# Starting twenty tiles of a mixture of experts before the last tokens are placed: a fused two-layer kernel on one Trainium2 core

## The chip, the cores and the metric

The kernel runs on one core of one Trainium2 chip. The metric is the device time of one execution in microseconds. The kernel before was timed three times; each time and the median are in the table below. One more execution was profiled, and every row of the trace is from that one. The engines are named as the profile names them: PE is TensorE (PEld its weight loads), DVE VectorE, ACT ScalarE, POOL GpSimd, and SP the queue of SyncE, which issues most of the loads.

## The reference, cut to what matters

Two layers, each of cross attention and a mixture of experts, on x of 2 x 2048 tokens by 512, with a context of 2 x 77 keys:

```python
x = x + L0_xattn(layernorm(x), ctx, ctx)     # 16 heads of 32, softmax over the keys, biases
x = x + L0_ffn(layernorm(x))                 # 8 experts, hidden 256, exact gelu
x = x + L1_xattn(layernorm(x), ctx, ctx)     # the same with transposed weights (and a mask of zeros)
x = x + L1_ffn(layernorm(x))                 # 8 experts, 128 wide, silu(x @ Wu) * (x @ Wv)

# both mixtures:
logits = x @ gate                            # 8 per token
topv, topi = top_k(logits, 2)
w = softmax(topv)                            # over the two chosen
out = sum over k of w[k] * expert[topi[k]](x)
```

The kernel computes a token only in the two experts that were chosen for it.

## The kernel before, in words

The 4096 tokens are 32 tiles of 128, in groups of four (ST), which makes eight steps (NS) of a software pipeline per layer. In step t an engine does the scores, softmax, probabilities and values of group t, the projection, residual, second normalisation and routing of group t-1, and early work (loads, first normalisation, queries) for later groups. Step NS (8) has only the later half: the last group's residuals, normalisation and routing. The order of an engine's instructions is written out by hand in its function `step` inside `attention`; the engines wait for each other by named semaphores. Every float32 product is made of three passes on TensorE over a high part of each operand and its remainder (the "low" part, made by a subtraction); so each expert weight has to be split into high and low: ScalarE copies the high part (`weights_high`), DVE (`up_low`) or GpSimd (`down_low`) subtracts it from the raw weight.

Routing of a group of four tiles: `router` and `logits` (TensorE, copied by ScalarE into `lg`); `choose` on DVE, which finds the best two of eight by reductions, comparisons and products, 13 short instructions that depend on each other, and writes the one-hot `hot` and the `gap` of the two logits; `ranks` on TensorE, prefix sums of `hot`; `place` on DVE, which adds each expert's running `base` and gets a slot number for each token and choice; `scatter` on GpSimd, which writes the tile's rows (x, its normalised form and the weights) by indirect DMA into `first_slots` and `second_slots` in DRAM, at the slot of the first and of the second choice, eight indirect DMAs in a group. The scatters of a group stand on GpSimd's queue one step after its placing; those of the last group come in an extra step NS+1.

After the last group is placed, DVE makes the tables (`route`, `tables`): from the counts of the experts, for each of 78 slot tiles of 128 rows (39 for the first choices, PHASE, then 39 for the second), its expert (`eid`), its first row (`row_u`) and how many of its rows are to be written `away` because they belong to nobody. Then the loop over slot tiles begins (`slots`, `experts`, unrolled by UN = 8, in a ring of XB = 4 buffers): SP loads a tile of rows and the partial result (`load_tokens`, `load_part`), TensorE transposes it, multiplies by the up weights, transposes the hidden activations, multiplies by the down weights; DVE and ScalarE split what lies between; DVE weighs and adds, GpSimd stores the result by indirect DMA. The first choices store `half_results`, the second ones add to them and store x after the layer, or the output. SP's `experts` waits for both tables, for the padding and for all scatters before the first load, and loads the next layer's context there; TensorE's waits for both expert tables and for all low parts of the weights.

The weights of experts 0 to 3 (EARLY = 4) are loaded during the attention, those of 4 to 7 in step 8, into buffers that the attention has left. ScalarE splits experts 0 and 1 at the end of step 7, 2 and 3 in step 8 and the others after it; DVE's `up_low` runs for experts 0 to 3 behind each residual of step 8 and for the others in `route`; GpSimd's `down_low` runs for three experts in step 8 and for five after the last scatter.

The slot buffers in DRAM have unwritten rows at the end of each expert's region; `fill_padding` writes finite numbers into the first 128 rows of each region ahead of any scatter, once, by six DMAs of rows of 2 KB or less that SP issues at the start of step 0. Together these are 8.58 MB, computed from the shapes. The loops of SP, TensorE and DVE over groups of eight slot tiles are `slot_loop`: a first group written out, a loop, the group in which the choices change written out, a loop, and a last group.

## Time and profile before

| what | us |
|---|---|
| median of three runs | 1748.6 |
| the three runs | 1748.60, 1745.08, 1749.54 |
| the profiled execution | 1750.72 |
| its span in the trace | 1748.9 |
| TensorE busy in it | 1430.8 (82%) |
| DVE busy | 1124.8 (64%) |
| ScalarE busy | 757.5 (43%) |
| GpSimd busy | 708.9 (41%) |
| mean granted clock of TensorE, as a share of full speed | 0.901 |

Busy time is summed over the span; it says how full an engine is, not that it sets the end. The span leaves out what lies around the trace, here 1.8 us of the profiled execution. The layers follow each other: the attention of layer 0 fills the trace up to about 623, its slot tiles up to about 900, the attention of layer 1 up to about 1500, and its slot tiles the rest.

### The profile page before, as it was taken

What the parts mean: (1) busy time and instruction counts of PE and PEld (TensorE: products, weight loads), DVE (VectorE), ACT (ScalarE), POOL (GpSimd) and SP (SyncE); (2) the same over time, 40 slices, a digit from 0 to 9 for tenths busy, and PEclk for the clock granted to TensorE, in tenths of its full rate; (3) what the DMA queues carried; (4) which work ended last, traced back from release to release, by engine and by line L of the source; (5) the groups of instructions that cost most, each with busy time, mean ns of one, the idle gap of its engine ahead of it and who ended that gap; (6) DMA issues with size and microseconds to landing.
All of it is one profiled execution on the core that took longest, in us unless ns stands there. A gap on an engine that the chain in (4) does not pass through costs nothing. (4 is left out here: it accounts for less than half of the span.)

```text
span 1748.9 us, 32604 instructions
## 1 busy us (share of the span) xinstructions
PE 1430.8 (82%) x8880; PEld 1261.9 (72%) x8881; DVE 1124.8 (64%) x2266; ACT 757.5 (43%) x1804; POOL 708.9 (41%) x851
## 2 busy tenths in 40 slices
PE   4439898998997279999994698898999974799896
PEld 2338787887886279989973687777888863688785
DVE  6247778777874535545565676787778755566565
ACT  2224454445434333333331665665576553333332
POOL 4023456445643632222233333464365345333233
PEclk7669999999997689999995899999899976899998
DMA  3421122312232567767750112223123244688685
GB/s 127 160 84 49 43 103 97 122 61 87 98 121 117 223 216 222 222 186 212 224 186 26 29 52 77 75 99 120 42 97 121 71 158 147 209 265 262 207 260 178
DMA packets 107721, 238.63 MB, mean 136 GB/s; under 512 B 21789, under 2 KB 21917, under 8 KB 106560
## 3 DMA queue, kind: packets, MB, share of 16 engines
q1 hardware_dynamic: 80544, 151.72, 29.1%
q0 software_dynamic: 27072, 85.62, 12.7%
q8 instruction: 52, 0.85, 0.2%
q14 instruction: 53, 0.43, 0.1%
HBM read 151.82 MB, written 101.50 MB: 145 GB/s over the span
## 5 line engine op out<-in xcount | busy, mean ns | idle before, releaser
L764 PEld LDWEIGHTS pA<-split 128*128 128x128 f32 x1872 | 246.3, 193 | 37.3 <-issue 27.7
L764 PE MATMUL pA<-split 128*128 x1872 | 257.8, 288 | 13.0 <-DVE split L1374 11.6
L1374 DVE TENSOR_TENSOR split<-pA,split 128x512 fp32r<-128x512 f32 x156 | 108.0, 692 | 188.5 <-ACT split L1008 188.3
L789 PE MATMUL pW<-split 128*128 x702 | 202.8, 416 | 0.0
L645 PE MATMUL pW<-split 128*128 128x512 f32 x768 | 199.5, 412 | 2.8 <-DVE split L1167 2.8
L606 PE MATMUL pW<-split 128*128 128x512 f32 x768 | 191.0, 399 | 6.8 <-DVE split L1193 6.7
L1496 POOL TENSOR_SCALAR veps<-mv 128x1 f32<-128x1 f32 x128 | 33.6, 262 | 379.4 <-DVE mv L1111 323.8
L1528 POOL TENSOR_TENSOR plain<-plain,rden 128x1232 f32<-128x1232 f32 x64 | 144.2, 2254 | 81.0 <-DVE rden L1147 80.2
L645 PEld LDWEIGHTS pW<-split 128*128 128x128 f32 x768 | 147.1, 198 | 33.1 <-DVE split L1167 3.6
L595 PE MATMUL pA<-split 128*128 128x308 f32 x768 | 139.9, 334 | 37.4 <-DVE split L1173 27.1
L606 PEld LDWEIGHTS pW<-split 128*128 128x128 f32 x768 | 144.0, 192 | 35.4 <-DVE split L1193 8.0
L674 PE MATMUL pW<-split 103*128 103x256 f32 (+1 forms) x1152 | 161.0, 304 | 5.6 <-DVE split L1183 5.5
L674 PEld LDWEIGHTS pW<-split 103*128 103x128 f32 (+1 forms) x1152 | 157.6, 213 | 6.5 <-DVE split L1183 6.4
L1183 DVE TENSOR_TENSOR split<-pA,split 103x512 fp32r<-103x512 f32 (+1 forms) x192 | 120.5, 683 | 57.1 <-ACT split L894 56.8
L1600 POOL DMA_INDIRECT half_results<-plain,to_row x78 | 75.9, 973 | 199.0 <-DVE plain L1401 196.2
L595 PEld LDWEIGHTS pA<-split 128*128 128x128 f32 x768 | 121.5, 207 | 45.1 <-DVE split L1173 24.1
L751 PE MATMUL pA<-ident,plain 128*128 128x128 f32 x624 | 96.7, 280 | 56.1 <-POOL split L1585 48.2
L860 ACT ACTIVATE plain<-plain,less_mx 128x77 f32<-128x77 f32 x512 | 131.4, 347 | 12.9 <-DVE less_mx L1132 12.9
L789 PEld LDWEIGHTS pW<-split 128*128 128x128 f32 x702 | 121.8, 191 | 18.5 <-issue 0.5
L659 PE MATMUL pA<-ident,plain 128*103 128x128 f32 (+1 forms) x768 | 105.7, 292 | 34.0 <-DVE split L1183 27.4
L913 ACT ACTIVATE plain<-plain,shift,rstd 128x512 f32<-128x512 f32 x64 | 52.0, 812 | 183.0 <-POOL shift L1500 182.9
L894 ACT ACTIVATE split<-pA 103x512 fp32r<-103x512 f32 (+1 forms) x192 | 100.3, 594 | 58.2 <-PE pA L659 58.2
(141 smaller groups left out, 2559.5 us busy)
## 6 DMA issues: line engine op xcount, KB each, us to landing
plain<-first_slots SPq DMA_DIRECT2D x78, 272.0 KB
plain<-half_results SPq DMA_DIRECT2D x78, 264.0 KB
plain<-first_slots SPq DMA_DIRECT2D x78, 256.0 KB
plain<-second_slots SPq DMA_DIRECT2D x78, 256.0 KB
plain<-x SPq DMA_DIRECT2D x64, 256.0 KB, 3.0
plain<-x_after_layer SPq DMA_DIRECT2D x64, 256.0 KB, 2.9
raw_ups<-L_up SPq DMA_DIRECT2D x16, 512.0 KB, 7.3
first_slots<-x SPq DMA_DIRECT2D x2, 2048.0 KB
```

The lines of the kernel that those rows point to most:

```text
L595: mm = pe.matmul(pA[:, g, 0:GK], qT[a][:, g, j * P:(j + 1) * P], kbd[b][:, row, g, :], start=(i == 0), stop=(i == 2))
L606: mm = pe.matmul(bank[:, :], oT[a][:, k, j * P:(j + 1) * P], wo[b][:, k, :], start=(k == 0 and i == 0), stop=(k == KD - 1 and i == 2))
L645: mm = pe.matmul(bank[:, :], wq[a][:, k, m * P:(m + 1) * P], xT[b][:, k, :], start=(k == 0 and i == 0), stop=(k == KD - 1 and i == 2))
L659: mm = pe.transpose(pA[0:b - a, c, g * P:(g + 1) * P], prob[:, j, g * GK + a:g * GK + b], ident[:, :])
L674: mm = pe.matmul(bank[:, 0:2 * P], vbd[a][0:r, of, g, c, :], pT[b][0:r, g, c, :], start=(c == 0 and i == 0), stop=(c == NCH - 1 and i == 2))
L764: mm = pe.matmul(bank, xgT[u % 2][a][:, k, :], w_up[b][:, bass.ds(e * (KD * HID) + k * HID, HID)], start=(k == 0 and i == 0), stop=(k == K ...
L789: mm = pe.matmul(pW[2 + u % 2][:, :], hT[u % 2][a][:, k, :], w_dn[:, bass.ds(e * (2 * nk * D) + (b * nk + k) * D, D)], start=(k == 0 and i ...
L860: last = act.activation(prob[:, j, c], prob[:, j, c], ACT.Exp, bias=less_mx[:, j % 2, h:h + 1])
L894: last = act.activation(pT[0][0:r, :, c, i * P:(i + 1) * P], pA[0:r, c, :].rearrange("p (g n) -> p g n", g=GROUPS), ACT.Copy)
L1183: last = dve.tensor_tensor(pT[1][0:r, :, c, i * P:(i + 1) * P], pA[0:r, c, :].rearrange("p (g n) -> p g n", g=GROUPS), f32(pT[0][0:r, :, c ...
L1374: dve.tensor_tensor(xgT[u % 2][1], pA[:, u % 2, :].rearrange("p (k n) -> p k n", k=KD), f32(xgT[u % 2][0]), ALU.subtract).then_inc(S["xg_l ...
L1528: pool.tensor_tensor(pr, pr, rden[:, i, :].unsqueeze(2).to_broadcast([P, HEADS, KEYS]), ALU.mult).then_inc(S["pn_ready"], 1)
```

## The change

Twenty slot tiles (SURE) of the first choices are known to be full once all groups but the last are placed: an expert has at least the whole tiles counted so far, and the count over the experts can't be less than 20. Their table is made in step 8 (`sure_tables`), and their loads wait for the scatters of all groups but the last. The counts used by these tiles are taken off (`used`) when the tables of the other 58 are made (`rest_...`), by DVE between the first eight slot tiles; SP waits for the padding, for the last group's scatters and for the rest of the table at slot tile 20, and loads the next context there. The splits of the expert weights move: experts 0 to 3 into step 7 and the beginning of step 8, expert 4 into step 8, 5 to 7 behind it, with other engines for some of the low parts. `choose` becomes `best_two`, two instructions of DVE per tile (the eight largest values in order, and their indices), for tiles 0 and 1 in the first half of the later loop over tiles and for 2 and 3 in the second half, and one comparison for the one-hot of the group. The padding becomes three DMAs of eight contiguous pieces each and is issued one step earlier. SP's and TensorE's loops over the first choices are written out. GpSimd's step 8 has its own order.

```diff
+SURE = (TOK - ST * P - E * (P - 1)) // P
...
-        def slot_loop(eng, step):
+        def slot_loop(eng, step, unrolled=False):
             step(0, UN, None)
-            with eng.Fori(1, PHASE // UN) as g:
-                step(g, UN, 0)
+            if unrolled:
+                for g in range(1, PHASE // UN):
+                    step(g, UN, None)
+            else:
+                with eng.Fori(1, PHASE // UN) as g:
+                    step(g, UN, 0)
...
# SP
                 for rows in (slot_d[0], slot_d[1], half_d):
-                    for at in range(0, rows.shape[1], D):
-                        n = min(D, rows.shape[1] - at)
-                        sp.dma_start(padding(rows)[:, :, at:at + n], some[:, :, 0:n]).then_inc(S["padded"], 16)
+                    n = P * rows.shape[1]
+                    sp.dma_start(rows.rearrange("(e r) d -> e (r d)", r=ROWS)[:, 0:n],
+                                 flat[0:E * n].rearrange("(e n) -> e n", n=n)).then_inc(S["padded"], 16)
...
-                        if l == 0:
-                            fill_padding()
...
+                    if isinstance(t, int) and t < 0 and l == 0:
+                        fill_padding()
...
                     for j in range(ST):
+                        if isinstance(t, int) and t == NS and j == 1:
+                            sp.wait_ge(S["ov_ready"], 2 * TILES * (l + 1))
+                            for e in range(EARLY, E):
+                                load_up(e)
+                        if isinstance(t, int) and t == NS and j == 2 and l == 0:
+                            load_down(E - 2)
+                            load_down(E - 1)
...
             def experts(l):
-                sp.wait_ge(S["rows_ready"], 2 * (l + 1))
-                sp.wait_ge(S["padded"], 16 * 6)
+                sp.wait_ge(S["pt_ready"], TILES * (l + 1))
+                sp.wait_ge(S["rows_ready"], 3 * l + 1)
                 for i in range(ST):
-                    sp.wait_ge(tb_free[i], 16 * (l + 1) + 32 * NS * (l + 1))
-                if l + 1 < LAYERS:
-                    load_context(l + 1)
+                    sp.wait_ge(tb_free[i], 16 * (l + 1) + 32 * (NS * (l + 1) - 1))
...
+                        if isinstance(j, int) and j == SURE:
+                            sp.wait_ge(S["padded"], 16 * 3)
+                            sp.wait_ge(S["rows_ready"], 3 * l + 2)
+                            for i in range(ST):
+                                sp.wait_ge(tb_free[i], 16 * (l + 1) + 32 * NS * (l + 1))
+                            if l + 1 < LAYERS:
+                                load_context(l + 1)
+                        if isinstance(j, int) and j == PHASE:
+                            sp.wait_ge(S["rows_ready"], 3 * l + 3)
...
# TensorE, experts
-                pe.wait_ge(S["eid_ready"], 2 * (l + 1))
-                pe.wait_ge(S["up_lo"], E * (l + 1))
-                pe.wait_ge(S["dn_lo"], E * (l + 1))
+                pe.wait_ge(S["eid_ready"], 3 * l + 1)
...
                         tokens(0, True)
                         tokens(1, True)
+                        pe.wait_ge(S["up_lo"], E * (l + 1))
+                        pe.wait_ge(S["dn_lo"], E * (l + 1))
...
# ScalarE, attention
-                        if isinstance(t, int) and t == NS and j in (1, 3):
-                            weights_high(l, 2 + j // 2)
...
+                    if isinstance(t, int) and t == NS:
+                        act.wait_ge(S["o_ready"], TILES * (l + 1))
+                        up_high(l, EARLY)
...
                                 probabilities(j)
+                            if isinstance(t, int) and t == NS - 1 and j in (1, 2):
+                                weights_high(l, 2 * j - 2)
...
                                 router(3)
+                            if isinstance(t, int) and t == NS and j == 0:
+                                down_high(l, EARLY)
...
                             values(0)
+                        if isinstance(t, int) and t == NS - 1 and h == 0:
+                            weights_high(l, 1)
...
                         exp_gap()
                     if isinstance(t, int) and t == NS - 1:
-                        weights_high(l, 0)
-                        weights_high(l, 1)
+                        weights_high(l, 3)
...
# DVE, attention
+                    def best_two(j):
+                        n = t - 1 + NS * l
+                        wait_apart(dve, S["lg_done"], 4 * (t - 1) + j + 1 + TILES * l)
+                        dve.max(top_v[:, j, :], lg[:, j, :]).then_inc(S["top_step"], 1)
+                        wait_apart(dve, S["top_step"], ST * n + j + 1)
+                        dve.max_index(top_i[:, j, :], top_v[:, j, :], lg[:, j, :]).then_inc(S["index_step"], 1)
                     def choose():
...
+                        wait_apart(dve, S["index_step"], ST * (t + NS * l))
+                        dve.tensor_tensor(hot[:, :, :, :], top_i[:, :, 0:2].unsqueeze(3).to_broadcast([P, ST, 2, E]),
+                                          iota[:, 0:E].unsqueeze(1).unsqueeze(1).to_broadcast([P, ST, 2, E]), ALU.is_equal
+                                          ).then_inc(S["hot_ready"], 1)
+                        dve.tensor_tensor(gap[:, :], top_v[:, :, 1], top_v[:, :, 0], ALU.subtract).then_inc(S["gap_ready"], 1)
...
                             residual(j)
-                        if isinstance(t, int) and t == NS:
-                            up_low(l, j)
+                        if isinstance(t, int) and t == NS and j == 0:
+                            down_low(l, 3)
+                        if isinstance(t, int) and t == NS and j == 1:
+                            sure_tables(l)
...
-                            if o and j == 2:
+                            if o and j in (0, 2):
+                                best_two(j)
+                                best_two(j + 1)
+                            if o and j == 3:
                                 choose()
+                            if isinstance(t, int) and t == NS - 1 and j == 2:
+                                up_low(l, 1)
+                                down_low(l, 1)
...
             def route(l):
-                up_low(l, EARLY)
-                tables(l)
-                for e in range(EARLY + 2, E):
+                for e in range(EARLY, E):
                     up_low(l, e)
+                down_low(l, E - 2)
+                down_low(l, E - 1)
...
# GpSimd, attention
+                    if isinstance(t, int) and t == NS:
+                        scatter(0)
+                        add_bias(0)
+                        scatter(1)
+                        add_bias(1)
+                        scatter(2)
+                        norm2(0)
+                        scatter(3)
+                        norm2(1)
+                        add_bias(2)
+                        norm2(2)
+                        add_bias(3)
+                        norm2(3)
+                        down_low(l, EARLY)
+                        down_low(l, EARLY + 1)
+                        return
...
-                for e in range(EARLY - 1, E):
-                    down_low(l, e)
                 slots(l)
```

Two more of DVE's splits in steps 7 and 8 (experts 0, 2 and the down part of 2) stand in the same manner behind the values. The 17 short instructions of `sure_tables` work on [128, 8] and [128, 20, 8] elements, and the 34 of the `rest_...` functions on [128, 16] and up to [128, 39, 8]; they are the steps of the old `tables` with the sure tiles taken off.

## Rows read from the trace of the kernel before

**Rows 1.** Waits of TensorE before each expert phase: us in total, times, longest.

```profile
PE pA L751 <- POOL split L1585: 26.8, 1, 26.8
PE pA L751 <- POOL split L1585: 21.4, 1, 21.4
```

**Rows 2.** Order in time, layer 0: start us, us, engine, line, operation [idle before].

```profile
590.21 0.18 ACT L874 ACTIVATE lg<-pW 128x8 f32<-128x8 f32 x1 [1.96 <-PE pW L635]
590.42 0.19 DVE L1220 TENSOR_REDUCE v<-lg 128x4 f32<-128x32 f32 x1 [5.99 <-ACT lg L874]
...
593.37 0.19 DVE L1224 TENSOR_TENSOR hot<-desc,best 128x32 bf16<-128x32 f32 x1
...
595.99 0.17 DVE L1252 CAST plain<-slot_f 128x4 uint32<-128x4 f32 x1
...
606.79 2.34 DVE L1362 TENSOR_TENSOR split<-raw_ups,split 128x1024 fp32r<-128x1024 f32 x2
607.58 12.94 POOL L1585 TENSOR_TENSOR split<-raw_downs,split 128x1024 fp32r<-128x1024 f32 x5
...
623.44 2.93 PE L764 MATMUL pA<-split 128*128 x12 [0.73 <-DVE split L1374]
```

**Rows 3.** Order in time, the same stretch of layer 1.

```profile
1472.08 0.18 ACT L874 ACTIVATE lg<-pW 128x8 f32<-128x8 f32 x1 [1.96 <-PE pW L635]
...
1499.92 2.92 PE L764 MATMUL pA<-split 128*128 x12 [0.73 <-DVE split L1374]
```

**Rows 4.** Order in time, residuals of tiles 2 and 3 in step 8.

```profile
575.83 0.69 DVE L1155 TENSOR_TENSOR plain<-pW,plain 128x512 f32<-128x512 f32 x1 [6.55 <-DMA second_slots<-plain,slot_u]
...
581.38 0.69 DVE L1155 TENSOR_TENSOR plain<-pW,plain 128x512 f32<-128x512 f32 x1 [2.74 <-DMA second_slots<-plain,slot_u]
...
1458.20 0.69 DVE L1155 TENSOR_TENSOR plain<-pW,plain 128x512 f32<-128x512 f32 x1 [7.40 <-DMA second_slots<-plain,slot_u]
```

**Rows 5.** Groups of instructions by shape, whole span: count | busy us, mean ns | idle before.

```profile
L1336 DVE TENSOR_TENSOR plain<-iota,starts 128x312 f32<-128x312 f32 x4 | 1.9, 474 | 0.1
L1362 DVE TENSOR_TENSOR split<-raw_ups,split 128x1024 fp32r<-128x1024 f32 x16 | 19.3, 1216 | 0.0
```

**Rows 6.** Order in time, the start of the kernel.

```profile
43.02 0.81 ACT L913 ACTIVATE plain<-plain,shift,rstd 128x512 f32<-128x512 f32 x1 [0.48 <-POOL shift L1500]
...
53.28 16.96 SPq L400 DMA_DIRECT2D first_slots<-x  x3
...
103.46 0.69 DVE L1109 BATCH_NORM_STATS2 st<-plain 128x6 f32<-128x512 f32 x1 [32.35 <-DMA plain<-x]
...
104.35 1.41 DVE L1132 TENSOR_REDUCE less_mx<-pA 128x16 f32<-128x1232 f32 x1
```

**Rows 7.** Order in time, DVE around the choice in steady steps.

```profile
418.65 1.85 DVE L1183 TENSOR_TENSOR split<-pA,split 103x512 fp32r<-103x512 f32 x3
...
1130.82 0.18 DVE L1220 TENSOR_REDUCE v<-lg 128x4 f32<-128x32 f32 x1
...
1133.94 1.88 DVE L1183 TENSOR_TENSOR split<-pA,split 103x512 fp32r<-103x512 f32 x3
```

**Rows 8.** Order in time, TensorE's up products at a group boundary of layer 1.

```profile
1542.36 1.69 PE L764 MATMUL pA<-split 128*128 x12
1546.57 1.69 PE L764 MATMUL pA<-split 128*128 x12 [1.27 <-DVE split L1374]
```

**Rows 9.** Stretches: us, busy (count) of PE, PEld, DVE, ACT, POOL, clock, DMA, GB/s.

```profile
53.28:104.35 51.07, 16.55 (x72) 13.23 (x70) 7.94 (x14) 5.87 (x10) 2.09 (x6) 0.67 0.52 184
5.00:15.00 10.00, 8.26 (x36) 7.21 (x37) 2.48 (x8) 5.72 (x15) 2.19 (x3) 1.00 0.95 372
90.00:95.00 5.00, 0.00 (x0) 0.00 (x0) 0.00 (x0) 0.00 (x0) 0.00 (x0) 0.50 0.52 198
650.00:700.00 50.00, 50.00 (x345) 46.18 (x345) 26.40 (x60) 18.02 (x44) 13.99 (x15) 1.00 0.74 221
1650.00:1700.00 50.00, 47.23 (x341) 42.21 (x340) 33.33 (x85) 17.50 (x52) 15.55 (x16) 1.00 0.83 262
```

More of the change, by code:

```diff
@@ new lines, in rest_steps @@
+            def rest_steps(l):
+                dve.scalar_tensor_tensor(out=picked[:, 0:2, :], in0=starts[:, :, :], scalar=-float(P), in1=count[:, :, :],
+                                         op0=ALU.mult, op1=ALU.subtract).then_inc(S["table_step"], 1)
+                link(dve.scalar_tensor_tensor(out=picked[:, 2:4, :], in0=used[:, :, :], scalar=float(P), in1=region[:, :, :],
+                                              op0=ALU.mult, op1=ALU.add), 1)
+                for k, of in ((0, first_of), (2, region_of)):
+                    dve.tensor_copy(of[:, :, 0:1], picked[:, k:k + 2, 0:1])
+                    link(dve.tensor_tensor(of[:, :, 1:E], picked[:, k:k + 2, 1:E], picked[:, k:k + 2, 0:E - 1], ALU.subtract))
```

180 lines of the change are left out of this document (109 added, 71 removed).

## The prediction, made before the changed kernel was run

> **What bounds the kernel now.** I read the mean of the runs first, then the waits, the chain of waits, the order in time around both expert phases, the times by shape, and stretches of the start and of the expert loops. The profiled execution took 1750.7 us with a span of 1748.9, 0.1% above the runs' median of 1748.6; the sum is made against 1750.7. In both layers TensorE stands still between its last router work and its first expert tile: the waits put 26.8 us in layer 0 and 21.4 us in layer 1 down to the vector of weight remainders that GpSimd makes [rows 1]. The order in time shows why. In layer 0 the last logits copy ends at 590.39; DVE chooses until 593.56 and places until 596.16; GpSimd scatters eight times and only from 607.58 to 620.52 splits five down weights; the first expert matmul starts at 623.44, 33.05 us after the logits [rows 2]. In layer 1 the same runs from 1472.26 to 1499.92, 27.66 us, with GpSimd's splits half as wide [rows 3]. One step earlier, DVE's residuals of tiles 2 and 3 wait on scatters that land late [rows 4]. At the start, DVE idles 32.35 us for a tile of x that is queued behind the padding [rows 6]. Elsewhere the two expert loops are close to TensorE's own pace [rows 9], and the attention steps pass through a serial stretch on DVE, in which the choice of experts lies [rows 7].
>
> **From logits to the first expert tile.** Removed from this path are GpSimd's eight scatters (about 11 us between 596.16 and 607.58), its five splits (12.94 us in layer 0) and the tables on DVE [rows 2]. What is left, counted from the last logits copy: for the last tile one largest-eight, its wait, one index search, the one-hot and the gap. The trace has neither operation. The nearest row is a reduction over 32 elements, 0.19 us, and a dependent step follows the last by 0.295 us (ten of them lie between 590.42 and 593.37) [rows 2]. I take 0.29 for the first and 0.4 for the search, which passes the row twice; with one-hot and gap 1.1 us where 3.15 were. Rank sums 0.4 and placing 2.15 stay [rows 2]: 3.65 us. Then DVE splits four up weights at 1.216 us each and two down weights: in layer 0 at the same 128x1024 size, six splits, 7.2 us; in layer 1 the down ones are half as wide, 0.6 each, 6.0 us [rows 5]. ScalarE's high halves take about 1 us each and stay ahead of it, as three experts are left to it after the gap; GpSimd's two down splits (12.94 / 5 = 2.6 us each [rows 2]) end about 6 us after the logits. One 0.7 us split of the first tile follows (TensorE's wait at 623.44 [rows 2]). Sum 11.55 in layer 0, 10.35 in layer 1: gains of 21.5 and 17.3 us. The scatters now start about 6 us after the logits and end by 17; the first stored result of the expert loop, queued behind them on GpSimd, is due about 18 to 20 us after the logits, so they stay hidden, but only just. If DVE's moved splits run beside GpSimd at the worst pace shown for two (2.34 us, the same 1.17 each [rows 2]) nothing changes; if each took GpSimd's 2.6, about 8 us per layer would be lost.
>
> **The last attention steps.** The weight work that moves into step 7 delays it: ScalarE's split of expert 1 (2.1 us) stands ahead of the third tile of probabilities, DVE's two splits ahead of the fourth, and the one-hot after it. I count 2.4 us in layer 0 and 1.35 in layer 1 until step 8 begins. There GpSimd scatters tiles 0 to 2 before the first normalisation, and loads of weights are issued up to 9 us earlier, ahead of the residual loads of tiles 2 and 3 on SP's queue. Following GpSimd's queue, residual 2 (575.83 before) comes at about 574.5, residual 3 (581.38) at about 579, and in layer 1 residual 2 (1458.20) at about 1454.5 [rows 4]. So the last logits are 2.6 us and 4.2 us earlier; bounds are nothing and the whole DMA wait (6.55 + 2.74, and 7.40). What is late next is GpSimd's normalisation of tile 3, then ScalarE, which splits expert 4's up weight during TensorE's transposes; if that load were late, the router would wait behind it on ScalarE. The first tables (17 short steps, about 4 us) fill DVE's wait for residual 2.
>
> **Steady steps.** Between the third and fourth tiles of probabilities DVE spends 3.12 us on the choice in layer 1, from 1130.82 to the next split at 1133.94 [rows 7], and the chain of waits runs through it. Four operations of two tiles remain there, 1.3 us; ScalarE's last queries of that step end only about then, so I count part of it; the one-hot and gap (0.35 us) come after. I take 0.75 us for each of six steps, 4.5 us. In layer 0 the pair for tiles 0 and 1 lands ahead of a split that starts at 418.65 with no idle time before it [rows 7]; that loses what the other pair gains: 0. Bounds: at one short step (0.16 us) per operation, 9 us gained over both layers; at the 0.48 us of a 312-element step [rows 5], 13 us lost.
>
> **Start.** The padding goes out after the second normalised tile, at about 44 instead of 53.28, but now two more tiles of x queue behind it. At its present length (50.2 us until the waiting tile is used) the first scores reach DVE 10.5 us after about 94, no sooner than the present 104.35; at a steady 198 GB/s for its 8.58 MB (computed from the code) 5 us sooner (6.9 for the padding, less some 2 for the two tiles) [rows 6, 9]. I take 2.5. The row speaks of a limit in the engines: a DMA share of 0.52 at 184 GB/s against 0.95 at 372 for the weights [rows 9], the same rate for each busy engine. The Trainium skill, "DMA: Bandwidth & Descriptors", section "Why a DMA increments its semaphore by 16 and not by 1", says that a DMA runs on the largest number of engines, up to 16, that divides the outermost size of both sides. The trace agrees (0.52 of 16); both forms here have an outermost 8, and by that rule this edit brings at most the 5 us.
>
> **Expert loops.** DVE takes in 34 table steps, some 10.0 us by the rows of the present tables (0.474 for 312 elements [rows 5], about 0.21 for the shortest with their wait), over eight tiles. Its idle time per tile is 1.64 us in layer 0 (345 matmuls in 50 us at 24 a tile: one tile every 3.47, and 26.40 busy) and 0.98 in layer 1 (341 at 20 a tile: 17 tiles, 33.33 busy) [rows 9]; the fourth tile takes 2.2. I charge 0 and 2.5 us; uncovered, 10 each. The context's 2.4 MB now load in the midst of layer 0's loop, a burst of 6.4 us at 372 GB/s [rows 9] against a lead of the partial results that I put at some 4 us, a little over one tile: 2.5 us, between 0 and 6.4. Without loops on SP and TensorE, layer 1's boundaries go: 4.21 us from 1542.36 to 1546.57 against some 2.79 between other tiles [rows 8], 1.4 at each of two and something less at entry and exit: 3 us gained, between 0 and 4; layer 0 shows no such step, so 0. The Trainium skill, "Runtime: NRT & Kernel Launch", section "Instruction fetch mechanics", holds that a taken branch can leave the prefetched window and wait for a fetch; layer 1's 4.21 us agrees, layer 0's even tiles do not; by the rule alone both layers would gain 3.
>
> **Sum.** Start -2.5, steady -4.5, layer 0 -2.6 - 21.5 + 2.5 = -21.6, layer 1 -4.2 - 17.3 + 2.5 - 3 = -22.0: -50.6, so 1750.7 - 50.6 = 1700.
>
> **Rivals.** *The padding stops being the limit* (0.12): if the long contiguous pieces ran at the weights' 372 GB/s, they would end after 23 us, near 67, and the start would gain about 24 instead of 2.5: 1679. For it: pieces of some 48 KB in place of 2 KB; against it: the full rate of each busy engine now. The "Bandwidth" section of the same page of the Trainium skill has larger transfers nearer the peak, which points this way; that is for loads spread over all engines. *Covers are missing* (0.20): the tables on DVE cost their 10 us in both layers, 17.5 more than charged, and the earlier logits (6.8) are lost to the burst of scatters and weights, the transfers for which the residuals wait already [rows 4]: 1724. *The head start is not had* (0.03): if the first tiles still waited for the last scatter to land, about 23 us after the logits, the gains are 10 and 4.7 instead of 38.8: 1724 too; against it, SP waits for one group less. *The largest-eight operations are dear* (0.04): eight of them in each of 16 steps on DVE's serial stretch. Without the choice the change gains 46.1 us, so at 0.36 us more than 0.29 each, 0.65 us, it is lost; at 0.8 us the time is about 1766. For it, two operations that no row shows; against it, 0.19 us for rows of 32 elements and 0.48 for 312. *As summed* (0.61): 1688 to 1714.
>
> **Range and chances.** The likeliest is 1700, its own range 1688 to 1714. Half of the fast-padding case and most of the covers case are taken in: 1682 to 1725. Changes within 0.3% (5 us) can't be told from none. Faster takes in all but the dear operations and a rest for several terms failing together: faster 0.93, same 0.03, slower 0.04.
>
> **What would show it.** Right: the wait of TensorE before the first expert tile falls from 26.8 and 21.4 us to about 8 to 10 and is ended by DVE; the first expert matmul comes about 11.5 and 10.4 us after the last logits copy; GpSimd's eight scatters lie beside the first expert tiles; the start still has an idle DVE of about 30 us. Wrong: an index search over 0.5 us; a share of DMA near 1 during the padding; gaps between the first 20 tiles ended by DVE or by partial results; the last logits later than 590 and 1472 less what the start gained.

## The result, and the profile after

The changed kernel takes 1694.7 us in the median of four runs (1692.25 to 1705.16) against 1746.8 for the kernel before (four runs, of which one was made beside these): a ratio of 0.9719, 95% interval 0.9669 to 0.9770, so 2.8% faster. The forecast was 1700. The profiled execution took 1695.2 us with a span of 1693.4, 55.5 us less span than before. The sum came out within 5 us of the forecast; several of its terms did not.

The page's summary of the changed kernel: span, then busy time of each engine.

```profile
span 1693.4 us, 32385 instructions
PE 1416.4 (84%) x8880; PEld 1242.2 (73%) x8881; DVE 1136.8 (67%) x2358; ACT 757.2 (45%) x1804; POOL 688.8 (41%) x841
```

TensorE does the same 8880 instructions in 14.4 us less, so part of the gain is a higher clock (mean granted clock 0.924 against 0.901). The rest is idle time. To see where it went, the two traces are cut at the same events: the last copy of a group's logits (ScalarE's `lg`), the first up product of an expert phase, and the up product of layer 0's last slot tile. First the kernel before: start us, us, engine, line, operation.

```profile
190.96 0.18 ACT L874 ACTIVATE lg<-pW 128x8 f32<-128x8 f32 x1
...
533.97 0.18 ACT L874 ACTIVATE lg<-pW 128x8 f32<-128x8 f32 x1
...
896.36 0.88 PE L764 MATMUL pA<-split 128*128 x6
...
1058.86 0.18 ACT L874 ACTIVATE lg<-pW 128x8 f32<-128x8 f32 x1
...
1416.61 0.18 ACT L874 ACTIVATE lg<-pW 128x8 f32<-128x8 f32 x1
```

The same events in the changed kernel.

```profile
183.53 0.18 ACT L886 ACTIVATE lg<-pW 128x8 f32<-128x8 f32 x1
...
523.63 0.19 ACT L886 ACTIVATE lg<-pW 128x8 f32<-128x8 f32 x1
...
577.24 0.18 ACT L886 ACTIVATE lg<-pW 128x8 f32<-128x8 f32 x1 [1.02 <-PE pW L645]
...
593.47 2.92 PE L772 MATMUL pA<-split 128*128 x12 [12.52 <-issue]
...
871.38 0.88 PE L772 MATMUL pA<-split 128*128 x6
...
1030.82 0.18 ACT L886 ACTIVATE lg<-pW 128x8 f32<-128x8 f32 x1
...
1381.13 0.19 ACT L886 ACTIVATE lg<-pW 128x8 f32<-128x8 f32 x1
...
1431.52 0.18 ACT L886 ACTIVATE lg<-pW 128x8 f32<-128x8 f32 x1 [1.45 <-PE pW L645]
...
1444.05 2.92 PE L772 MATMUL pA<-split 128*128 x12 [9.19 <-DVE split L1458]
```

With the ends of both layers' last logits and the first expert products from [rows 2, 3], the stretches between these events changed as follows (us; the forecast's terms beside them):

| stretch | forecast | measured |
|---|---|---|
| start, to the first group's logits | -2.5 | -7.4 |
| steady steps, layer 0 | 0 | -2.9 |
| last step, layer 0 | -2.6 | -2.6 |
| last logits to first expert product, layer 0 | -21.5 | -17.0 |
| expert loop, layer 0, to its last tile | +2.5 | +5.0 |
| from there to the first logits of layer 1 | 0 | -3.1 |
| steady steps, layer 1 | -4.5 | -7.4 |
| last step, layer 1 | -4.2 | -5.1 |
| last logits to first expert product, layer 1 | -17.3 | -15.3 |
| expert loop, layer 1 | -0.5 | +0.3 |
| sum | -50.6 | -55.5 |

The waits of TensorE that answer to [rows 1] are about half as long.

```profile
PE pA L772 <- issue: 12.5, 1, 12.5
PE pA L772 <- DVE split L1458: 9.2, 1, 9.2
```

The forecast was 8 to 10 us, ended by DVE. Layer 1's wait is that. Layer 0's is longer and ends on "issue", time in which the trace shows nothing that TensorE waited for. The order in time of the changed kernel's layer 0 shows two reasons.

```profile
576.30 2.34 POOL L1704 TENSOR_TENSOR split<-raw_downs,split 128x1024 fp32r<-128x1024 f32 x1 [3.67 <-ACT split L1010]
...
578.13 0.59 DVE L1248 TENSOR_TENSOR hot<-top_i,iota 128x64 bf16<-128x64 uint32 x1
...
581.01 2.35 POOL L1704 TENSOR_TENSOR split<-raw_downs,split 128x1024 fp32r<-128x1024 f32 x1 [2.37 <-ACT split L1010]
581.08 2.31 DVE L1271 CAST slot_u<-slot_f 128x8 uint32<-128x8 f32 x1
583.37 4.62 DVE L1446 TENSOR_TENSOR split<-raw_ups,split 128x1024 fp32r<-128x1024 f32 x4
587.91 2.34 DVE L1441 TENSOR_TENSOR split<-raw_downs,split 128x1024 fp32r<-128x1024 f32 x2
590.18 1.27 DVE L1458 TENSOR_TENSOR split<-pA,split 128x512 fp32r<-128x512 f32 x2
```

The cast of 128x8 slot numbers took 2.31 us, where the cast beside it in the kernel before took 0.17 [rows 2]; it began 0.07 us behind a split of GpSimd and ended with it. The one-hot, too, ends with a GpSimd split (578.72 against 578.64). The first half of DVE's last row ends at about 590.8 and frees the first tile, but the product starts at 593.47.

The other two places that went another way are slot tile 20 of layer 0, where five loads of the next context precede the tile on SP's queue:

```profile
647.38 0.34 SPq L378 DMA_DIRECT2D plain<-ctxT  x1
...
651.95 0.37 SPq L513 DMA_DIRECT2D plain<-first_slots  x1
...
661.21 1.12 PE L759 MATMUL pA<-ident,plain 128*128 128x128 f32 x4 [4.80 <-DMA plain<-first_slots]
```

and the start, which answers to [rows 6]: the padding leaves at 43.69, and the tile behind it is used 44.2 us later, not 50.2.

```profile
43.69 0.85 SPq L401 DMA_DIRECT2D first_slots<-x  x1
...
87.87 0.69 DVE L1133 BATCH_NORM_STATS2 st<-plain 128x6 f32<-128x512 f32 x1 [27.02 <-DMA plain<-x]
```

### The profile page after: what moved, and what is told of

The parts are those of the page before. It is cut to its first block and busy times, and to the rows that moved or that the text cites. A ratio compares the mean times of both kernels' runs of the same rounds, so it can differ in the third digit from the quotient of the medians.

```text
span 1693.4 us, 32385 instructions
## 1 busy us (share of the span) xinstructions
PE 1416.4 (84%) x8880; PEld 1242.2 (73%) x8881; DVE 1136.8 (67%) x2358; ACT 757.2 (45%) x1804; POOL 688.8 (41%) x841
## 3 DMA queue, kind: packets, MB, share of 16 engines
q0 software_dynamic: 27072, 85.62, 13.2%
## 5 line engine op out<-in xcount | busy, mean ns | idle before, releaser
L772 PEld LDWEIGHTS pA<-split 128*128 128x128 f32 x1872 | 244.8, 193 | 58.6 <-issue 49.5
L1601 POOL TENSOR_SCALAR veps<-mv 128x1 f32<-128x1 f32 x128 | 28.8, 225 | 359.0 <-DVE mv L1135 309.5
L684 PE MATMUL pW<-split 103*128 103x256 f32 (+1 forms) x1152 | 152.9, 294 | 8.1 <-DVE split L1207 8.1
L684 PEld LDWEIGHTS pW<-split 103*128 103x128 f32 (+1 forms) x1152 | 148.6, 201 | 9.5 <-DVE split L1207 9.4
L605 PE MATMUL pA<-split 128*128 128x308 f32 x768 | 131.7, 322 | 14.6 <-DVE plain L1159 8.3
L605 PEld LDWEIGHTS pA<-split 128*128 128x128 f32 x768 | 115.3, 197 | 20.9 <-DVE plain L1159 10.9
L669 PEld LDWEIGHTS pA<-ident,plain 128*103 128x103 f32 (+1 forms) x768 | 91.4, 165 | 44.6 <-issue 41.3
```

Source lines behind the costliest of these rows:

```text
L605: mm = pe.matmul(pA[:, g, 0:GK], qT[a][:, g, j * P:(j + 1) * P], kbd[b][:, row, g, :], start=(i == 0), stop=(i == 2))
L669: mm = pe.transpose(pA[0:b - a, c, g * P:(g + 1) * P], prob[:, j, g * GK + a:g * GK + b], ident[:, :])
L684: mm = pe.matmul(bank[:, 0:2 * P], vbd[a][0:r, of, g, c, :], pT[b][0:r, g, c, :], start=(c == 0 and i == 0), stop=(c == NCH - 1 and i == 2))
L772: mm = pe.matmul(bank, xgT[u % 2][a][:, k, :], w_up[b][:, bass.ds(e * (KD * HID) + k * HID, HID)], start=(k == 0 and i == 0), stop=(k == K ...
```

## The experiments

Each edits the changed kernel. Runs of one kernel differ by up to 13 us, so effects under about 5 us are read from stretches of the trace, between the events of the table above. These repeat unequally well. In the traces of the changed kernel and of the experiments that leave a stretch as it is, the two ways from the last logits to the first product repeat within 0.04 us and six steady steps within some 4. But the first group's logits come at 183.7 to 186.7 (183.7 in the changed kernel's own trace), the last step of layer 1 takes 50.4 to 52.5 us (50.4), and the stretch between the layers 159.6 to 164.3 (159.6; 162.7 in the kernel before).

**The head start alone.**

```diff
-                    sp.wait_ge(tb_free[i], 16 * (l + 1) + 32 * (NS * (l + 1) - 1))
+                    sp.wait_ge(tb_free[i], 16 * (l + 1) + 32 * NS * (l + 1))
```

> SP waits for all scatters, the last group's too, before it loads the first slot tile; everything else as changed. In layer 0 the last scatter is issued at 595.3 and ends at 596.3; with some 2 us to land and 3.6 us for the first load (the median from issue to landing of these loads), a transpose and two splits of 0.6 and 0.7 us, the first expert matmul comes at about 604 instead of 593.5, 10 us later, and some 10 us later in layer 1: about 1715. The rival, that the weights' splits and not the rows hold the first tile (they end at 590.3): no later than 596, time within 5 us of 1695. If it is 10 us each, the tables and splits that moved, and not the head start alone, gave the rest of the shorter way from logits to experts (17.0 and 15.3 us).

1723.6 us (ratio to before 0.9897, 0.9873 to 0.9920). SP issues the first load at 600.97, when the last scatter, issued at 597.0, has landed, and TensorE waits for it (order in time, layer 0).

```profile
600.97 4.84 SPq L513 DMA_DIRECT2D plain<-first_slots  x5
603.80 1.09 PE L759 MATMUL pA<-ident,plain 128*128 128x128 f32 x4 [22.97 <-DMA plain<-first_slots]
...
607.33 2.92 PE L772 MATMUL pA<-split 128*128 x12 [1.01 <-issue]
```

From the last logits (579.09) it is 28.2 us to the first product, 12.2 more than with the head start; in layer 1 the same stretch grew by 13.2. About 10 each were expected. So the head start is 25 of the 32 us that these two stretches gained, and the earlier splits and tables without it leave 4.8 and 2.1. The head start without them was not run.

**The choice.** The 13 instructions of the kernel before are put back at their old place.

```diff
-                            if o and j in (0, 2):
-                                best_two(j)
-                                best_two(j + 1)
-                            if o and j == 3:
+                            if o and j == 2:
                                 choose()
```

> The choice of the best two is made by the 13 short instructions of the kernel before, at their old place, everything else as changed. If the two operations per tile are what the attention steps gained (2.9 us over steps 1 to 6 of layer 0, 7.4 us in layer 1) and 1.85 us after the last logits of each layer, the time rises by about 14 us to 1709. By the terms of the prediction (0 and 4.5 us, and 2.05 us twice) it rises by 8.6 us to 1704. The rival, that the steps gained by their other start or by the loads and that the choice is hidden there: only the 3.7 us after the logits, 1699.

1715.2 us (0.9813, 0.9794 to 0.9832): 20 us lost, more than either figure; the stretches below account for 15 of them. The two operations themselves are short, in the changed kernel (count, busy us, mean ns):

```profile
L1243 DVE FIND_INDEX8 top_i<-top_v,lg 128x8 uint32<-128x8 f32 x64 | 10.3, 160 | 0.0
L1241 DVE MAX8 top_v<-lg 128x8 f32<-128x8 f32 x64 | 9.9, 154 | 10.1 <-ACT lg L886 10.1
```

In the place of [rows 7], between the third and fourth tiles of probabilities, the pair of a steady step of layer 1 starts 0.84 us ahead of the next split, where the old choice took 3.12:

```profile
1100.23 0.16 DVE L1241 MAX8 top_v<-lg 128x8 f32<-128x8 f32 x1
...
1101.07 1.88 DVE L1207 TENSOR_TENSOR split<-pA,split 103x512 fp32r<-103x512 f32 x3
```

Undoing them adds 2.6 and 2.4 us behind the last logits, 3.2 us to the steady steps of layer 0 and 6.8 us to those of layer 1: 15.0 us, near the 14 expected. Most of the other 6 us of the two traces' spans stand in the start (2.9), the last step of layer 1 (1.6) and its expert loop (1.5), which differ by as much between runs that leave them alone. Six steady steps of layer 1 as a stretch, changed and with the old choice (us, busy and count of PE, PEld, DVE, ACT, POOL, clock, DMA, GB/s):

```profile
1031.00:1381.32 350.32, 311.95 (x1962) 273.70 (x1963) 265.86 (x526) 225.16 (x646) 177.99 (x226) 0.98 0.30 103
```

```profile
1039.97:1397.05 357.08, 319.31 (x1959) 282.38 (x1959) 269.19 (x513) 224.86 (x646) 177.83 (x225) 0.94 0.30 101
```

The kernel before has 357.74 us there, at 0.94 too. With the short choice the mean granted clock is 0.98, and TensorE's same matmuls take 7 us less. The single steps of the changed kernel agree: one at 1.00 takes 58.7 us and the next, at 0.97, 60.3.

```profile
1031.00:1089.68 58.68, 51.89 (x333) 45.42 (x333) 45.58 (x91) 38.23 (x109) 30.63 (x41) 1.00 0.27 94
1089.68:1149.97 60.29, 53.73 (x336) 47.18 (x337) 46.25 (x92) 38.22 (x109) 30.60 (x41) 0.97 0.26 91
```

The shorter stretch on DVE and the higher clock come together in every run here; how much of the 1.1 us a step belongs to which is open.

**GpSimd's two splits.** Moved to DVE, behind its own.

```diff
-                        down_low(l, EARLY)          # GpSimd, step 8
-                        down_low(l, EARLY + 1)
...
-                down_low(l, E - 2)                  # DVE, route
-                down_low(l, E - 1)
+                for e in range(EARLY, E):
+                    down_low(l, e)
```

> The low parts of experts 4 and 5 of the down weights are made by DVE, behind its other splits, instead of by GpSimd during the choice and the placing. If GpSimd's splits hold DVE's short instructions up (the one-hot takes 0.59 us where its mean is 0.24, the cast of the slot numbers 2.31 where 0.17 was; in layer 1 the token step 1.07), these return to 0.24, 0.17 and 0.17, the placing ends 2.5 us earlier in layer 0 and 0.9 us in layer 1, and DVE then has two splits more, 2.3 and 1.3 us: the first expert matmul comes within 0.5 us of where it was in both layers, and the time stays at about 1695. The rival, that these instructions are slow by themselves: they stay as long, and the first matmul comes 2.3 and 1.3 us later, 1699.

1698.7 us (0.9717, 0.9696 to 0.9737), the changed kernel's time within the spread of its runs. The short instructions lose their excess (the cast in the changed kernel, then in the experiment: 2.2 us less; the one-hot and the step that advances `token` lose 0.4 and 0.9 us).

```profile
L1271 DVE CAST slot_u<-slot_f 128x8 uint32<-128x8 f32 x16 | 4.9, 305 | 1.6
```

```profile
L1271 DVE CAST slot_u<-slot_f 128x8 uint32<-128x8 f32 x16 | 2.7, 172 | 1.6
```

So GpSimd's work held them up, not their own cost. The first product came 1.0 us earlier after the logits in layer 0 and 0.6 us later in layer 1, where the two splits that DVE takes over cost more than the hold-up. The Trainium skill, "SBUF — State Buffer", section "Who interferes with whom", says that VectorE and GpSimd share a port pair as an exclusive lock: casts and tensor-scalar operations can take it, in a mode that uses both ports, and then the one that comes second blocks until the other has finished; operations with two SBUF inputs contend with a GpSimd operation that reads SBUF. The trace agrees in all three: a cast (2.31 us for 0.17), a tensor-scalar step (1.07 for 0.17, in layer 1) and the two-input one-hot (0.59 for 0.23), each ending within 0.1 us of a split of GpSimd. In which mode the short ones ran, no row shows.

**TensorE's register reads.**

```diff
                     if first:
+                        read_experts(3)
                         tokens(0, True)
                         tokens(1, True)
                         pe.wait_ge(S["up_lo"], E * (l + 1))
                         pe.wait_ge(S["dn_lo"], E * (l + 1))
-                    read_experts(3)
+                    if not first:
+                        read_experts(3)
```

> TensorE reads the first three expert numbers into registers before it waits for the low parts of the weights, not after. If these reads are what stands between DVE's last split and the first expert matmul (in layer 0 the split of the first tile ends at about 590.9 and the matmul starts at 593.47; in layer 1 it is about 1442.5 and 1444.05), the first matmul comes 2.4 us earlier in layer 0 and 1.3 us in layer 1, and the time falls by 3 to 4 us to about 1691.5. The rival, that a low part lands later than the rows show or that the first tile is what is late: no change, 1695.

The stretch from logits to first product falls from 16.05 to 13.71 us in layer 0 and from 12.36 to 11.06 in layer 1, and TensorE's wait is now ended by DVE:

```profile
592.99 1.28 DVE L1460 TENSOR_TENSOR split<-pA,split 128x512 fp32r<-128x512 f32 x2
593.93 2.92 PE L772 MATMUL pA<-split 128*128 x12 [8.47 <-DVE split L1460]
...
597.35 2.79 PE L772 MATMUL pA<-split 128*128 x12
```

The reads are what the "issue" was. The time did not follow: 1699.1 us (0.9722, 0.9703 to 0.9740). 0.9 us goes back at once, as the second tile's products still run at the low clock (granted 0.55 over them, where the changed kernel has 0.89: 2.79 us for 1.86); the profiled run is also 3 us longer at the start and 3 us between the layers, where the edit changes nothing. A gain of 2 to 3 us can't be told here from the spread of the runs.

**The context's loads**, one at a time instead of all five at tile 20.

```diff
-                            if l + 1 < LAYERS:
-                                load_context(l + 1)
+                        if l + 1 < LAYERS and isinstance(j, int) and j in (22, 25, 28, 31, 34):
+                            load_context(l + 1, (22, 25, 28, 31, 34).index(j))
```

> The five loads of the next context are issued one at a time ahead of slot tiles 22, 25, 28, 31 and 34 instead of all five ahead of tile 20. If it is their burst on SP's queue that holds up the tile-20 load in layer 0 (one interval of 10.29 us between up products where the others take 3.47), that interval falls to about 3.5 and the time by 5 to 7 us, to about 1688 to 1690; single loads of 1 MB may cost up to 2 us each. The rival, that tile 20 waits for the last group's scatters or for the rest of the tables: the interval stays at about 10.3 and the time at 1695; layer 1, which has the same waits and no such loads, speaks against it with no long interval at tile 20.

1692.1 us (0.9693, 0.9659 to 0.9727). The long interval is gone, and single loads disturb nothing: up products come every 3.47 us, here with one of the loads between.

```profile
652.31 1.60 PE L778 MATMUL pA<-split 128*128 x12
655.33 0.44 SPq L380 DMA_DIRECT2D plain<-ctxT  x1
655.77 1.59 PE L778 MATMUL pA<-split 128*128 x12
```

From the first product to tile 20 layer 0 takes 6.7 us less, which is the loss. The waits for the scatters and the table still stand ahead of tile 20, so they were not what held it.

**The padding, in three forms.** The old form (six DMAs, pieces of 2 KB or less) at the new place; the new form with an outermost size (the slowest dimension of its access pattern, 8 in the changed kernel) of 16; and that, one DMA each in steps 4, 5 and 6.

```diff
-                    sp.dma_start(rows.rearrange("(e r) d -> e (r d)", r=ROWS)[:, 0:n],
-                                 flat[0:E * n].rearrange("(e n) -> e n", n=n))
+                    sp.dma_start(rows.rearrange("(e r) d -> e (r d)", r=ROWS)[:, 0:n].rearrange("e (h m) -> h e m", h=16),
+                                 flat[0:E * n].rearrange("(e h m) -> h e m", e=E, h=16))
```

> The padding goes out at its new place in the old form, six DMAs of pieces of 2 KB or less. In the changed kernel it is issued at 43.7 and the tile of x that waits behind it is used at 87.9, 44.2 us later (before: 53.28 and 103.46, 50.2 us), so if the pieces matter the wait is some 50 us again, that tile is used at about 94 and the first logits come 4 to 6 us later than in the changed kernel's runs (183.7 to 186.7), the time by as much: about 1700. If only the number of busy engines sets the pace (a DMA share of 0.52 in both forms), the wait stays at about 44 us and the time at 1695.

> The padding's three DMAs have 16 as their outermost size instead of 8; the pieces become a sixteenth as long (some 33 KB). If 8 of 16 engines did the work before because the outermost size was 8, the DMA share goes from about 0.52 to near 1 and the rate from about 200 to 372 GB/s or more, the padding ends after some 23 us, at about 67, DVE's idle time of 27.0 us before 87.87 shrinks to some 5, and the first logits come 15 to 20 us earlier: about 1677. The rival, a limit of DRAM-to-DRAM copies or of the queue that does not depend on the split: the share may rise but the rate stays near 200 GB/s, and the time at 1695.

> The padding, with an outermost size of 16, goes out in steps 4, 5 and 6 of layer 0, one DMA in each, where the DMA share is about 0.3; nothing reads it before slot tile 20. If the tile of x behind it is what the start waits for, DVE's idle time before that tile (27.0 us in the changed kernel, 13.8 with the padding split over 16) goes to nearly nothing and the first logits come 13 us earlier than with the split alone (171.0), at about 158; the steps 4 to 6 have transfers to spare. Time 1684.1 - 13 = about 1671. The rival, another wait of the start right behind (weights, the first normalisations): the first logits stay at 165 to 171 and the time at 1678 to 1684; or the steps 4 to 6 lose what the start gains.

The old form at the new place: 1710.8 us (0.9792, 0.9763 to 0.9822), where 1700 was expected, and the first logits at 191.5, as before the change. That is 5 to 8 us later than in the traces with the new form; another 4.7 us of its trace stand between the layers, where the edit changes nothing. Split over 16: 1684.1 us (0.9657, 0.9625 to 0.9690), the first logits at 171.0, 12.7 to 15.7 us earlier than with an outermost 8; DVE still idles 13.8 us before the waiting tile, where 5 were expected. From the padding's first or second DMA to the use of the tile behind it, old form, changed kernel, 16:

```profile
44.08:93.84 49.76, 15.85 (x60) 11.93 (x58) 5.17 (x9) 4.72 (x8) 2.11 (x6) 0.64 0.54 192
```

```profile
44.59:87.87 43.28, 14.87 (x56) 11.42 (x56) 4.48 (x8) 4.57 (x7) 2.10 (x6) 0.66 0.53 217
```

```profile
44.69:75.06 30.37, 15.11 (x56) 11.58 (x56) 4.57 (x9) 4.57 (x7) 2.10 (x6) 0.72 0.93 308
```

The new form, with long pieces and three DMAs for six, raises the rate from 192 to 217 GB/s at the same DMA share; the outermost size nearly doubles the share, though it makes the pieces shorter. The rule cited in the prediction from the Trainium skill, "DMA: Bandwidth & Descriptors", section "Why a DMA increments its semaphore by 16 and not by 1", is borne out in both directions: an outermost 8 held the share at 0.53 to 0.54 in either form, and 16 brought 0.93.

Late padding: 1691.3 us (0.9699, 0.9676 to 0.9723), no better than the changed kernel's. The first logits came at 158.2, as expected, but each of the three steps with a padding DMA takes 63.5 to 64.8 us where it took 56.6, here the first of them (late padding, then the same step with the padding at the start over 16).

```profile
273.03:337.83 64.80, 54.10 (x333) 47.76 (x333) 45.55 (x91) 27.26 (x50) 30.61 (x41) 0.95 0.42 149
```

```profile
287.47:344.11 56.64, 51.78 (x333) 45.77 (x333) 45.47 (x91) 27.27 (x50) 30.61 (x41) 1.00 0.27 94
```

Over these steps DVE's residuals wait 22.2 us for scatters; with the padding at the start over 16 the same steps show 0.7 us of it.

```profile
DVE plain L1179 <- DMA second_slots<-plain,slot_u: 22.2, 4, 7.8
```

A DMA share of 0.3 is no free space where each step waits for short transfers: a bulk copy beside them cost the step 7 to 8 us, whether it moved 4.3 MB (8.2 us) or 2.1 (6.9 and 8.0). Where the scatters were held up, in a queue or on the DMA engines, was not tested.

**The head of each group of eight tiles.** TensorE keeps two expert numbers over the head of a group and reads one per tile; or, instead, DVE's, ScalarE's and GpSimd's loops over the first choices are written out too.

```diff
+                    carried = isinstance(g, int) and 1 <= g <= PHASE // UN
+                    expert = kept[-2:] if carried else []
...
-                    read_experts(3)
+                    if not carried:
+                        read_experts(3)
...
-                        if u:
+                        if u or carried:
                             read_experts(1)
...
+                    kept.extend(expert)
```

```diff
-                slot_loop(dve, step)
+                slot_loop(dve, step, True)     # and for act and pool
```

> In the written-out groups of slot tiles TensorE keeps the last two expert numbers of the group before and reads one per tile, instead of three at the head of each group. If these reads make the longer interval at each group's head in layer 1 (3.6 to 4.3 us at tiles 8, 16, 24, 32 against about 2.8), these four intervals fall to about 2.8 and the first choices of layer 1 take some 4 us less; layer 0, where TensorE is always busy, stays. Time about 1691. The rival, the loops of DVE, ScalarE and GpSimd that are still loops: the four intervals stay at 3.6 to 4.3, time 1695.

> DVE, ScalarE and GpSimd have their loops over the first choices written out too. If a taken branch or the code behind it holds these engines up at a group's head, the longer intervals of layer 1 at tiles 8, 16, 24 and 32 (3.6 to 4.3 us) fall to about 2.8, time about 1691. If it is TensorE's three reads, they stay, time 1695; the second choices, still loops, keep theirs in both cases.

In the changed kernel the intervals at the heads of layer 1's groups, at tiles 8, 16, 24 and 32, stay long (3.65 to 4.32 us), with TensorE's and SP's loops written out, and they are 3.47 to 3.96 with all five loops written out. With one read per tile they are gone, all four (2.67 to 2.85). Tile 24, changed kernel, then one read per tile:

```profile
1510.93 1.60 PE L772 MATMUL pA<-split 128*128 x12
1515.25 1.70 PE L772 MATMUL pA<-split 128*128 x12 [1.34 <-DVE split L1458]
```

```profile
1517.37 1.59 PE L774 MATMUL pA<-split 128*128 x12
1520.19 1.70 PE L774 MATMUL pA<-split 128*128 x12
```

So the reads make these intervals, not the loops; but nothing is gained. From its first product to that of tile 38, layer 1 takes 111.1 us in the changed kernel, 112.7 with one read per tile and 111.5 with all loops written out (110.4 before, and 110.3 to 113.2 in the other experiments); other intervals grew. The times are 1704.4 (0.9756, 0.9727 to 0.9784) and 1701.7 us (0.9757, 0.9727 to 0.9788). What holds the mean at some 2.9 us a tile was not tested; SP's waits in this stretch of the changed kernel name the stores of the partial results, whose buffers the next loads need.

```profile
SPq L525 <- DMA half_results<-plain,to_row: 22.4, 24, 3.6
```

**Together.** Late padding, spread context and early reads; and the same with DVE making GpSimd's two splits in layer 0.

> Late padding, the context's loads spread, and the three register reads ahead of the waits, all together. If they add up: 1694.7 less 24 for the padding, 7 for the context, and 1 to 3.7 for the reads (their gain before the first tile was 2.3 and 1.3 us, part of which the clock took back at the second tile): 1660 to 1663. If the gains overlap or the reads cost elsewhere: up to 1668.

> The same, and in layer 0 alone GpSimd's two splits are made by DVE, where that brought the first expert matmul 1.0 us earlier by itself. With the reads out of the way the first matmul waits for DVE's last split, so the 1.0 us may be kept: 0 to 1 us less than the other, which the runs can't tell apart; the way from the last logits to the first matmul in layer 0 is to be 12.5 to 13.7 us where it was 13.7 with the reads alone.

1684.2 (0.9664, 0.9643 to 0.9684) and 1684.7 us (0.9652, 0.9629 to 0.9676), not the 1660 to 1668 expected, which counted the late padding as a gain. In layer 0 the first product comes 13.7 and 13.5 us after the logits. In layer 0 the first logits come 26 us earlier and the steady steps take 20.5 and 23.0 us longer, so late padding leaves some 3 to 6 of the 24 that were counted. The ratios lie below the changed kernel's 0.9719, though their intervals overlap its own a little, as does that of the padding over 16 by itself. That padding together with the spread context and the early reads was not run.

## Why the forecast was right in its sum and not in all its steps

**Logits to the first expert tile: right mechanism, two costs missing.** The forecast for layer 0 was 11.55 us and 16.05 were measured, 10.35 and 12.36 in layer 1. The choice took 1.3 us with its hold-up, against 1.1; the splits took what was counted (4.62 + 2.34 against 7.2; six of 1.216 are 7.3). The step that failed is "Rank sums 0.4 and placing 2.15 stay": the placing ran beside GpSimd's splits, which the change had moved there, and took 4.3 us in layer 0 and 3.0 in layer 1. The prediction did ask what DVE's splits lose beside GpSimd, but not what the short instructions lose. The other missing cost is the register reads between the last wait and the first product, 2.3 and 1.3 us; in the kernel before they stood behind earlier waits. The hold-up of the short instructions (2.5 and 0.9 us, with the one-hot) and the reads together are 4.8 us in layer 0 and 2.2 in layer 1, about the whole miss of 4.5 and 2.0.

**Last steps: the size as forecast, not all its parts.** 2.6 for 2.6 and 5.1 for 4.2 (2.1 to 3.6 and 2.9 to 5.1 over all the traces). The waits for scatters before residuals 2 and 3 [rows 4] are gone, as reasoned. But counted from step 7's last logits, step 8's first residual does not come 2.4 and 1.35 us later: it comes 0.6 earlier in layer 0 and 0.35 later in layer 1. What takes part of the gain back instead is a wait of residual 1 for a scatter, 4.86 and 3.68 us.

**Steady steps: mis-sized.** 0 and 4.5 us were forecast, 2.9 and 7.4 came. "Four operations of two tiles remain there, 1.3 us" was 0.84. In layer 0 "that loses what the other pair gains: 0" failed; whether the first pair cost less than the second gained, or the clock made up for it (TensorE's busy time there fell by 2.6 us), is open. The old choice put back shows that the choice is the cause.

**Start: the bound, not the middle.** 2.5 was taken between 0 and 5; the first scores came 5.7 us earlier (98.64 for 104.35) and the logits 7.4. In the experiments with the same start they came 4.6 to 5.8 and 4.5 to 7.1 earlier, so the bound of 5 is about what the padding gives. The old form at the new place gains nothing, which is the lower bound as it was reasoned, so the whole gain is the form's.

**Context: beyond its bound.** 2.5 was taken from 0 to 6.4, and tile 20 lost some 7: the lead that was to absorb the burst did not show, as the tile's own load is issued behind the burst (651.95).

**Loops written out: wrong.** 3 us were forecast in layer 1 and none came. "Without loops on SP and TensorE, layer 1's boundaries go" took three register reads for a loop's cost, and an interval for a loss that other intervals take up. The rule on instruction fetch that the prediction weighs there from the Trainium skill, "Runtime: NRT & Kernel Launch", section "Instruction fetch mechanics", shows in no run here: writing all five loops out left the heads at 3.47 to 3.96 us. The tables on DVE fit the 2.5 that were charged: layer 1's first eight tiles take 1.2 us longer than before in the changed kernel's trace, and 1.3 to 2.7 in the experiments'.

**The sum** came out by luck in part: what was undervalued (start 4.9, steady steps 5.8, last steps 0.9, and 3.1 between the layers) outweighed what was overvalued (the ways to the first tile 6.5, the loops 3.3) by no more than 5. The steady steps, the ways to the first tile and the context are clear of the spread of the runs. Of the start's 4.9, other traces with the same start show as little as 2.0. The 3.1 are not shown to be a gain of the change: with the same code between the layers other traces take as long as the kernel before, or longer.

The rivals did not decide. Covers held: the scatters run from 584.28 to 596.28 in layer 0, across its first product at 593.47, and its tiles still come every 3.47 us; up to tile 20 TensorE's only wait there is the 4.80 us for that tile's rows, and in layer 1 none exceeds 1 us. The largest-eight operations are cheap, 0.15 and 0.16 us each (for dear ones of 0.8 us that rival's own terms give 1770, not 1766). The padding was faster only by an eighth (217 for 192 GB/s). "The head start is not had" left 10 and 4.7 us in the forecast and 4.8 and 2.1 in the experiment that takes it away.

## What to carry to other kernels

When work is moved beside a serial chain of short instructions, ask which of them that work can hold up, and which register reads then stand between the last wait and the first product. Give a bulk DMA an outermost size of 16 (here 308 GB/s for 217), and a place where nothing waits for short transfers beside it: in steps that wait for scatters it cost 7 to 8 us each, at a DMA share of 0.3. A long interval is a loss only if the ones around it don't grow when it goes.

## What the runs showed of the hardware that had not been expected

A 128x8 cast on DVE took 2.31 us, 14 times its 0.17, while GpSimd split a 128x1024 weight. A largest-eight over 8 elements takes 0.154 us and its index search 0.160, behind a load of the values of 0.092. Stretches filled mostly by DRAM-to-DRAM copies moved 192 GB/s with pieces of 2 KB or less, 217 with long pieces at an outermost size of 8, and 308 at 16. The same 1960 matmuls of six attention steps took 319.7 us of TensorE at a mean clock of 0.94 and 312.0 at 0.98.
